# Reordering the setup of a fused transformer kernel: x by quarters, weights in another order, constants prepared inside the first feed-forward

**Trace summary.** The page is one execution under the profiler, slowest core; times in us unless marked ns, Lnnn a source line. Parts: engine busy times, 40 slices in busy tenths (PEclk is TensorE's granted clock), DMA queues, the critical chain, the costliest instruction groups (busy, mean ns, idle before and its releaser), DMA issues. The chain is left out here.

```text
span 2462.9 us, 56322 instructions
## 1 busy us (share of the span) xinstructions
PE 2116.9 (86%) x23398; PEld 1565.7 (64%) x23398; DVE 1809.3 (73%) x2815; ACT 1462.6 (59%) x2389; POOL 1058.3 (43%) x800
## 2 busy tenths in 40 slices
PE   2799999998989868999868999999989997597968
PEld 1566666666666645555536667676666664495758
DVE  3688888888888646777727888888888884563556
ACT  0477776766666515666546776766666674363635
POOL 4665555545555210000035565655555450550245
PEclk8799999999999968999979999999999998698979
DMA  7000000079999995000000000000000003121122
GB/s 151 1 2 1 2 2 2 1 78 105 111 137 129 126 127 51 2 2 2 2 1 1 2 2 2 2 2 2 2 2 2 1 2 76 54 66 37 35 75 80
DMA packets 211376, 90.91 MB, mean 37 GB/s; under 512 B 79700, under 2 KB 206721, under 8 KB 210996
## 3 DMA queue, kind: packets, MB, share of 16 engines
q1 hardware_dynamic: 202596, 72.27, 24.5%
q0 software_dynamic: 6080, 11.76, 1.5%
q10 hardware_dynamic: 2448, 3.28, 0.6%
HBM read 24.31 MB, written 63.41 MB: 36 GB/s over the span
## 5 line engine op out<-in xcount | busy, mean ns | idle before, releaser
L490 POOL TENSOR_TENSOR work<-work,rot_tables 128x512 f32<-128x512 f32 x256 | 382.6, 1515 | 317.3 <-ACT work L594 317.3
L498 POOL TENSOR_TENSOR work<-work 128x1024 f32<-128x1024 f32 x128 | 304.8, 2381 | 283.6 <-DVE work L924 278.4
L941 DVE TENSOR_TENSOR work<-work,small 128x1024 f32<-128x1024 f32 x128 | 234.4, 1833 | 56.6 <-ACT small L608 50.1
L924 DVE TENSOR_TENSOR work<-work,rot_tables 128x1024 f32<-128x1024 f32 x128 | 219.3, 1713 | 11.6 <-ACT work L594 11.6
L1081 DVE TENSOR_REDUCE small<-psum 128x4 f32<-128x1024 f32 x128 | 156.6, 1223 | 90.3 <-PE psum L1582 88.5
L1482 PE MATMUL psum<-centered,ffn_w 128*128 128x256 f32 x768 | 191.2, 401 | 3.0 <-DVE centered L985 2.9
L705 ACT ACTIVATE work<-psum 128x1024 f32<-128x1024 f32 x128 | 131.0, 1024 | 88.7 <-PE psum L1582 88.4
L1323 PE MATMUL psum<-qkv_w_hi,h_hi 128*128 128x512 f32 x384 | 180.0, 469 | 2.2 <-ACT work L594 2.2
L1420 PE MATMUL psum<-work 64*128 64x128 f32 (+1 forms) x2048 | 178.9, 304 | 0.0
L1482 PEld LDWEIGHTS psum<-centered,ffn_w 128*128 128x128 f32 x768 | 146.0, 197 | 31.2 <-DVE centered L985 4.4
L1453 PE MATMUL psum<-work,v 128*32 128x192 f32 (+1 forms) x4096 | 164.8, 302 | 0.0
(11 more groups left out here) (279 smaller groups left out, 5266.1 us busy)
## 6 DMA issues: line engine op xcount, KB each, us to landing
h_area<-mean_weights SPq DMA_DIRECT2D x24, 2048.0 KB
tile_x<-h_area SPq DMA_DIRECT2D x39, 128.5 KB, 2.1
stage<-in_consts ACTq DMA_DIRECT2D x1, 2817.0 KB, 12.0
tile_x<-h_area SPq DMA_DIRECT2D x39, 64.5 KB, 1.8
work<-in_x SPq DMA_DIRECT2D x4, 512.0 KB, 27.2
expert_w<-in_ew SPq DMA_DIRECT2D x1, 2048.0 KB, 8.4
expert_w<-in_ew SPq DMA_DIRECT2D x8, 256.0 KB, 6.6
work<-y_tokens SPq DMA_DIRECT2D x4, 512.0 KB, 6.1
```

The source lines that it names most:

```text
L490: last = pool.tensor_tensor(b[:, :, :, o_], a[:, :, :, i_], tab[:, l, 1, t, :, o_].unsqueeze(2).to_broadcast([P, 2, HEADS, 32]), ALU.mult)
L498: pool.tensor_tensor(rC[:, t, :], rC[:, t, :], rB[:, t, :], ALU.add).then_inc(f_sum, 1)
L924: dve.tensor_tensor(g(rC[:, t, :]), g(rA[:, t, :]), tab[:, l, 0, t, :, :].unsqueeze(2).to_broadcast([P, 2, HEADS, DH]), ALU.mult)\
L941: dve.tensor_tensor(c_, c_, sm[0][:, 96 + 16 * t:112 + 16 * t].unsqueeze(2).to_broadcast([P, 16, DH]), ALU.mult).then_inc(f_nrm, 1)
```

**Old kernel.**

| what | value |
|---|---|
| time, median of 3 runs | 2474.99 us (2468.91 to 2475.39) |
| the profiled execution: time, span | 2465.03 us, 2462.9 us |
| busy, share of the span | PE 86%, DVE 73%, ACT 59%, POOL 43% |
| before the first TensorE work | 32.99 us |
| x copied by DVE (L879) | 37.65 us to 42.52 us |
| attention's constants on DVE (L884 to L893) | 42.90 to 49.95 us |
| foldings and splits of the ffn weights on DVE (L897, L858, L859, L900) | 49.95 to 57.2 us |
| DMA, mean busy share of the 16 engines, 0 to 32 us, 32 to 44 us, from 44 us | 1.14, 0.92, 0.00 |
| granted TensorE clock, 0 to 32 us, 32 to 44 us, 44 to 65 us, 65 to 100 us, 100 to 140 us | 1.00, 0.89, 0.50, 0.71, 0.91 |

**Computes.**

```python
x = L0_attn_x
x = x + 0.5 * _L0_ffn_ref(_layernorm(x), ...)     # two macaron layers: local attention and gated ffn
x = x + _L0_attn_ref(_layernorm(x), ...)          # 16 heads, alibi
x = x + 0.5 * _L0_ffn_ref(_layernorm(x), ...)     # the same weights again
x = x + 0.5 * _L1_ffn_ref(_layernorm(x), ...)     # 8 experts, one per token
x = x + _L1_attn_ref(_layernorm(x), ...)          # linear attention
x = x + 0.5 * _L1_ffn_ref(_layernorm(x), ...)
```

```python
def _layer(x, wqkv, qs, ksc, wo, lg, lb, w1, b1, w2, b2):
    h = shift_token(x)
    q, k, v = jnp.split(h @ wqkv, 3, axis=-1)
    q = l2norm(q) * qs; k = l2norm(k) * ksc
    q, k = rotary_xpos(q, k)
    x = x + local_attention(q, k, v) @ wo
    h = shift_token(x)
    h = (h - mu) / jnp.sqrt(var + 1e-05) * lg + lb
    a, g = jnp.split(h @ w1 + b1, 2, axis=-1)
    return x + (a * gelu(g)) @ w2 + b2
```

**Change tried.** x is waited for by quarters, and TensorE waits for the identity matrix alone before its transposes. ScalarE instead of VectorE copies the transposed x. The loads of wqkv and w1 go ahead of those of wo and w2, which get a semaphore of their own that is waited for at item 1. The 12 loads of q and k scales become 6. The small loads of `ffn` (ln_b, ln_g, b2, b1) go ahead of the others. VectorE's foldings and splits stand inside the steps of `ffn(0)`: qkv_split(0) and b1_added at item -2, w1_folded and qkv_split(1) at item -1, the attention's weights and rows at item 0. An unused copy of the router and the identity is dropped.

```diff
+        N_C = 4 + 6
+        N_W = 3
+        N_WO = HEADS + HC
+        N_FIRST = 15
+        N_SMALL = 11
...
             for q in range(4):
-                sp.dma_start(xin[:, 8 * q:8 * q + 8, :], x_t[:, 8 * q:8 * q + 8, :]).then_inc(x_loaded, 16)
+                sp.dma_start(xin[:, 8 * q:8 * q + 8, :], x_t[:, 8 * q:8 * q + 8, :]).then_inc(x_loaded[q], 16)
             sp.wait_ge(ready, 4)
             for l in range(DEPTH):
                 sp.dma_start(raw_qkv[:, l, :], io["wqkv"][l]).then_inc(w_loaded, 16)
+                for g in range(2):
+                    a = o2 - o1 + g * HC * P
+                    sp.dma_start(rest[l][:, a:a + HID], io["w1"][l][:, g * HID:(g + 1) * HID]).then_inc(w_loaded, 16)
+            for l in range(DEPTH):
...
+                if f == 0:
+                    for q in range(8):
+                        act.wait_ge(xT_ready, q + 1)
+                        act.activation(X[:, 2 * q:2 * q + 2, :].rearrange("p s t -> p (s t)"), R[q // 4][:, q % 4, :], ACT.Copy)\
+                            .then_inc(xT_sb, 1)
...
+                    if i == 1:
+                        act.wait_ge(fold, 2)
...
-            for q in range(8):
-                dve.wait_ge(xT_ready, q + 1)
-                dve.tensor_copy(X[:, 2 * q:2 * q + 2, :].rearrange("p s t -> p (s t)"), R[q // 4][:, q % 4, :])\
-                    .then_inc(xT_sb, 1)
-            dve.wait_ge(small_loaded, 16 * N_SMALL)
-            link(dve.tensor_copy(wr_eye[:, 0:NE], wr[:, :]))
-            link(dve.tensor_copy(wr_eye[:, NE:NE + P], eye[:, :]))
...
+            def qkv_split(l):
+                dve.wait_ge(w_loaded, 16 * N_W * DEPTH)
+                link(split(qw_hi[:, l, :], qw_lo[:, l, :], raw_qkv[:, l, :]))
+
+            def b1_added():
+                for l in range(DEPTH):
+                    dve.wait_ge(lbw, l + 1)
+                    last = dve.tensor_tensor(b1[:, l, :], b1[:, l, :], R[0][:, l, 0:2 * HC], ALU.add)
+                    if l < DEPTH - 1:
+                        link(last)
+                last.then_inc(fold, 1)
+                dve.wait_ge(fold, 1)
+
+            def w1_folded():
+                for l in range(DEPTH):
+                    w1r = rest[l][:, o2 - o1:o3 - o1]
+                    link(dve.tensor_scalar(w1r, w1r, lng[:, l:l + 1], None, ALU.mult))
+
+            def attn_weights():
+                dve.wait_ge(small_loaded, 16 * N_SMALL)
+                link(dve.tensor_scalar(raw_qk[:, 0:4 * P], raw_qk[:, 0:4 * P], float(ADH) ** -0.5, None, ALU.mult))
+                link(split(aw_hi[:, :], aw_lo[:, :], raw_qk[:, :]))
...
+                last = dve.tensor_copy(qk_vals[:, g, :], part(name + "_vals"))
+                if g == 1:
+                    last.then_inc(fold, 1)
+                    dve.wait_ge(fold, 2)
...
+                    if i == 0:
+                        attn_weights()
                     if pre:
                         x_center(n)
+                    if i == -2:
+                        qkv_split(0)
+                        b1_added()
+                    if i == -1:
+                        w1_folded()
+                        qkv_split(1)
+                    if i == 0:
+                        attn_rows(0)
                     if new:
                         qk_norm(i, 0)
...
+                    if i == 0:
+                        attn_rows(1)
...
-            pe.wait_ge(c_loaded, 16 * N_C)
+            pe.wait_ge(eye_loaded, 16)
...
-            pe.wait_ge(w_loaded, 16 * N_W * DEPTH)
-            pe.wait_ge(small_loaded, 16 * N_SMALL)
             pe.wait_ge(xT_sb, 8)
...
+            def b1_products():
+                pe.wait_ge(w_loaded, 16 * N_W * DEPTH)
+                pe.wait_ge(first_loaded, 16 * N_FIRST)
...
+                    if i == -1:
+                        b1_products()
+                    if i == 0:
+                        pe.wait_ge(fold, 1)
+                    if i == 1:
+                        pe.wait_ge(fold, 2)
+                        pe.wait_ge(wo_loaded, 16 * N_WO * DEPTH)
```

More of the change, by code:

```diff
@@ L192, in build @@
         wr = sb("router", [P, NE])
-        wr_eye = sb("router_eye", [P, NE + P])
         br = sb("router_bias", [P, NE])
@@ L286, in build @@
         x_done = sem("x_done")
-        x_loaded, w_loaded, small_loaded, c_loaded = sem("x_loaded"), sem("w_loaded"), sem("small_loaded"), sem("c_loaded")
+        x_loaded, w_loaded, small_loaded, c_loaded = [sem(f"x_loaded{q}") for q in range(4)], sem("w_loaded"), sem("small_loaded"), sem("c_loaded")
+        eye_loaded, wo_loaded, first_loaded = sem("eye_loaded"), sem("wo_loaded"), sem("first_loaded")
         ready, xT_ready, xT_sb = sem("ready"), sem("xT_ready"), sem("xT_sb")
@@ L355, in build @@
         block_ = ctx.enter_context(nc.Block())
-        N_C = 5 + 12
-        N_W = 6 + HEADS
-        N_SMALL = 26
+        N_C = 4 + 6
[3 more added lines that the diff above has]
+        N_SMALL = 11
         N_EW = 2 * NE + 2
@@ L376, in _ @@
                     sp.dma_start(r[32 * q:32 * q + 32, 2 * g * P:(2 * g + 2) * P].rearrange("p (z n) -> p z n", z=2),
[L377 to L380, removed]
+                                 io["wo"][l][h * DH:(h + 1) * DH, :].rearrange("(z p) n -> p z n", z=2)).then_inc(wo_loaded, 16)
                 for c in range(HC):
@@ L383, in _ @@
                     a = o3 - o1 + c * P
-                    sp.dma_start(r[0:n, a:a + P], io["w2"][l][c * P:c * P + n, :]).then_inc(w_loaded, 16)
+                    sp.dma_start(r[0:n, a:a + P], io["w2"][l][c * P:c * P + n, :]).then_inc(wo_loaded, 16)
             sp.wait_ge(x_done, 1)
@@ L430, in _, with load_first, load @@
             moe(1)
+        def load_first(eng):
+            n = 0
+            def load(dst, src):
+                nonlocal n
+                n += 1
+                eng.dma_start(dst, src, allow_slow_non_contiguous=True).then_inc(first_loaded, 16)
+            load(lnb[:, :], io["ln_b"].rearrange("l p -> p l"))
+            load(lng[:, :], io["ln_g"].rearrange("l p -> p l"))
+            load(b2[:, :], io["b2"].rearrange("l p -> p l"))
+            for l in range(DEPTH):
+                for g in range(2):
+                    for c in range(HC):
+                        m = min(P, HID - c * P)
+                        load(b1[0:m, l, g * HC + c:g * HC + c + 1],
+                             io["b1"][l, g * HID + c * P:g * HID + c * P + m].rearrange("(p a) -> p a", a=1))
+            assert n == N_FIRST, n
         def load_small(eng):
@@ L449, in load_small @@
             load(lb_[:, :], io["proj_b"].rearrange("(p a) -> p a", a=1))
[L450 to L458, removed]
             load(wr[:, :], io["wr"])
@@ L470, in _ @@
             pool.wait_ge(ready, 4)
+            load_first(pool)
             load_small(pool)
@@ L822, in load @@
                 act.dma_start(dst, src, allow_slow_non_contiguous=True).then_inc(c_loaded, 16)
-            load(eye[:, :], const("eye"))
+            act.dma_start(eye[:, :], const("eye")).then_inc(eye_loaded, 16)
             load(stage[:, :], io["consts"][:, 0:N_STAGE])
+            for g, name in enumerate(("q_scale", "k_scale")):
+                load(scl[:, :, g, 0, :], io[name].partition_broadcast(P))
+                for s_ in range(2):
+                    a_, b_ = 32 * s_, 32 - 32 * s_
+                    load(scl[:, :, g, 1, a_:a_ + 32], io[name][:, b_:b_ + 32].partition_broadcast(P))
             load(lo_q[:, :], const("lo_q"))
@@ L828, in _ @@
             load(block[:, :], const("block"))
[L829 to L835, removed]
             act.wait_ge(ready, 11)
-            act.wait_ge(xT_sb, 8)
             ffn(0)
@@ L875, in _, with attn_rows @@
                             scl[:, l, g, c, :].unsqueeze(1).to_broadcast([P, TILES, DH]), ALU.mult))
-            for q in range(8):
-                dve.wait_ge(xT_ready, q + 1)
-                dve.tensor_copy(X[:, 2 * q:2 * q + 2, :].rearrange("p s t -> p (s t)"), R[q // 4][:, q % 4, :])\
-                    .then_inc(xT_sb, 1)
-            dve.wait_ge(small_loaded, 16 * N_SMALL)
-            link(dve.tensor_copy(wr_eye[:, 0:NE], wr[:, :]))
-            link(dve.tensor_copy(wr_eye[:, NE:NE + P], eye[:, :]))
-            link(dve.tensor_scalar(raw_qk[:, 0:4 * P], raw_qk[:, 0:4 * P], float(ADH) ** -0.5, None, ALU.mult))
-            link(split(aw_hi[:, :], aw_lo[:, :], raw_qk[:, :]))
-            for g, (name, scale) in enumerate((("q", float(ADH) ** -0.5), ("k", 1.0))):
+            def qkv_split(l):
[10 more added lines that the diff above has]
+            def w1_folded():
+                for l in range(DEPTH):
+                    w1r = rest[l][:, o2 - o1:o3 - o1]
[4 more added lines that the diff above has]
+                link(split(aw_hi[:, :], aw_lo[:, :], raw_qk[:, :]))
+            def attn_rows(g):
+                name, scale = (("q", float(ADH) ** -0.5), ("k", 1.0))[g]
                 link(dve.scalar_tensor_tensor(out=col_rows[:, g, :], in0=bias_rows[:, g, :], scalar=scale,
```

(21 more changed lines are left out.)

**Effect.** New time over old: 0.9955, so close to no change.

The changed kernel took 2458.45 us (median of 13 runs, 2454.28 to 2464.36), the kernel before 2468.26 us (13 runs, 2462.53 to 2475.39). The ratio is 0.9955, with a 95% interval of 0.9944 to 0.9967: 0.45% faster, 9.8 us by the medians. The profiled execution has a span of 2458.0 us, against 2462.9 us before.

A forecast was written before the change was run, and what follows sets the result against it. One chain was taken to bound the kernel where the change acts, with no engine full. A start 15.3 us earlier less a 2.8 us charge gained 12.5 us: 2474.99 - 12.5 = 2462.5 us, range 2454 to 2471.

The forecast's parts named there:

- The start: Item 0's first qkv product: forecast at 49.7 us instead of 64.99 us, 15.3 us earlier.
- the last quarter of x: Setup, ahead of the transposes: left landing at 33 us, with x complete near 35.5 us.
- the weights were there: Setup: up and qkv weights loaded at 41 us, where the last weight landed at 43.79 us before.
- the charge for the constants inside item 0: VectorE in item 0: 7 us of attention constants, partly absorbed by waits of 2.31 and 0.79 us, charged 2.8 us.
- TensorE waits for the last constant at item 1: Item 1: ScalarE and PE wait for fold 2, included in the 2.8 us charge.
- the later stages only shifted: Stages after the setup and first items: shifted only, with no gain or loss of their own.

**Why the prediction was right about the time, and where its sum was wrong.**

**The main cause.** The setup was one chain of work on VectorE, and the largest lasting part of the gain is that x's eight copies (4.87 us) left that chain for ScalarE. The traces were compared at VectorE's first cosine product of item 15, the last sequence of the first layer in the pipelined first feed-forward (item k is sequence k's pass). There the changed kernel leads the kernel before by 8.8 us; it measured 2458.45 us against 2468.26 us. With every folding and constant put back in front and only the copies on ScalarE (with quarters and the new order of loads), the lead was 7.1 us; with the copies put back on VectorE in that same kernel it was 0.5 us. With only the copies put back in the changed kernel it was 4.0 us. So the copies are worth 6.6 us in one pair and 4.8 us in the other. 4.1 and 3.0 us of that were there at item 1's first product; the rest came in the next stretch, together with a higher granted clock.

The visible feature of the change, some 14 us of foldings and constants moved behind the first norms, added only 1.7 us on top of the copies (3.5 us where VectorE copies x). That is a sum of two moves of opposite sign: with the foldings and bias products moved and the constants left ahead the lead was 12.2 us, 5.1 us more than with all ahead, and moving the constants too took 3.5 us of it back. These leads are read in one trace of each kernel. From item 2's first product to item 15 all eight traces took 322.7 to 322.9 us, but the first product's start varies by 1.4 us between traces with the same work ahead of it, and the whole times do not separate most of these kernels.

**The start was forecast well.** The prediction was that the first qkv product would come at 49.7 us, 15.3 us earlier, because the folding would leave the front and the weights and bias products would set the start. It came at 49.97 us, 15.0 us earlier. Single terms were off: the last quarter of x was still late, with x complete at 37.85 and not 35.5 us, and the weights were there at 41.95 and not 41 us. The first did not set the start, since TensorE still waited 0.55 us for the weights; the second cost about 1 us.

**The step that failed is the charge for the constants inside item 0.** The prediction charged 2.8 us for 7 us of constants, since VectorE had waits there that would absorb the rest. The stretch from item 0's first qkv product to item 1's took 27.43 us instead of 19.36 us, so the charge is 8.1 us. With the constants left out of the computation, and with them TensorE's wait for the last of them, it took 19.19 us again, which shows that these are all of it. The traces show what the charge left out:

- VectorE's operations there run beside GpSimd's long products. The same four operations took 4.67 us beside GpSimd's work and 2.15 us in the same item once GpSimd was idle; all constants took 11.0 us and not 7.05 us. GpSimd was slowed in part too: its pair of products behind the first constants took 3.18 us, and 2.47 us in the kernel without the constants, while the product after it took the same 3.2 us in both. The Trainium skill, page "SBUF — State Buffer", section "SBUF: two separate sides", says that VectorE and GpSimd share a port pair that, for the VectorE operations it lists, one instruction holds whole while the other waits; the trace agrees: the operation that took 2.38 us and not 0.68 us started beside GpSimd's product and ended at 68.01 us, 0.55 us after it.
- TensorE waits for the last constant at item 1, ahead of the transposes of item 0's q and k. The prediction named this wait and gave it no price of its own. In the changed kernel the norms that the transposes need were done at 73.27 us, and TensorE went on at 75.50 us, when the last constant was ready. TensorE reads these constants first at 869.8 us.
- Moving the constants behind both norms, where they took 8.3 us, did not help: item 1 started at 80.12 us instead of 77.40 us. The norms were done at 69.91 us there, and TensorE waited until 78.22 us for the last constant alone. No kernel moved that wait, so how the 8.1 us divide between the wait, the constants' length and the copy of the turned k that VectorE makes behind them stays open. Ahead of the first norm the constants cost 4.6 us, since VectorE was idle there for part of the time, waiting for x and the weights. With the constants there item 1 started at 74.26 us, 3.1 us earlier than in the changed kernel.

**What came back.** The prediction had the later stages only shifted, and one of them was not. By these numbers the gain at item 1 was 7.0 us and not the 12.5 us of the prediction, which should have made the time some 5 us worse than forecast. By item 15 it was 8.8 us. Between item 1's first product and item 2's, the mean granted clock of TensorE was 0.88 after the change and 0.73 before, and the stretch took 25.56 us instead of 27.43 us. The other six kernels lie the same way: 25.0 and 25.1 us at 0.90, and 26.4, 26.4, 27.2 and 27.6 us at 0.73 or 0.74. That the clock makes the difference is read from these rows; no kernel isolated it, and what sets it well or badly in this stretch stays open.

**The end.** The trace's lead is 8.2 us at the last rotation of the second feed-forward (2021.59 us before, 2013.37 us after), so the middle of the kernel only shifts, as forecast. At the end of the two profiled spans it is 4.9 us, while the medians differ by 9.8 us. Executions of one kernel spread by 10 to 13 us, and the 1 us between 8.8 and 9.8 us is not resolved. The forecast gain of 12.5 us lies within the interval of the ratio (8 to 14 us), but the trace shows that its sum was too high. The forecast of 2462.5 us was also taken from a first median of 2474.99 us, which was 6.7 us above the median of 13 runs; the gain is thus the fairer comparison. That the time came so near the forecast is in part luck: the charge was 5.3 us too low, the clock gave some 2 us back, and the kernel before had been taken 6.7 us too slow.

**What to carry to other kernels.**

Before work is moved off a front, find which engine's chain makes that front, and first try giving a piece of it to an engine that is idle there: here 4.9 us of copies on idle ScalarE brought more than 14 us of work pushed into the pipeline. Judge each piece of work by itself: of the pieces moved here the foldings gained 5.1 us and the constants lost 3.5 us. Work put into a pipeline's first items costs its full duration unless its engine has idle time just there, and more if it shares ports with a busy neighbour; price it with the durations beside that neighbour. Look also at who waits for the moved work, and where: here TensorE waited at item 1 for constants that it reads 790 us later. Waiting for them only where they are read is the next thing to try; no run here did. Judge a setup change some items into the steady loop, not at the first product: 15.0 us at the first product were 8.8 us at item 15.

**What the runs showed of the hardware.**

VectorE's element-wise operations slowed by 1.2 to 3.5 times beside GpSimd's (0.43 to 0.50 us and 0.68 to 2.38 us for the two extremes of one group). GpSimd's spans, which are rough, changed less evenly against the kernel without the constants: a pair of products 2.47 to 3.18 us, a cast 0.39 to 0.86 us, a product 3.21 to 3.20 us, a subtraction 1.58 to 0.78 us.

ScalarE copied a 128x512 f32 tile from PSUM in 0.60 us, and VectorE eight of them in 4.87 us, 0.61 us each: for this copy it does not matter which engine has it.

Waiting for x by quarters did not give an early last quarter. The quarters were turned at 5.90, 17.22, 26.80 and 35.25 us, while a load of constants of 2817 KB shared the DMA engines; the last was later than the whole of x before (32.99 us). Other loads were reordered too, and which of these moves delayed it is not shown.

The granted clock in the table of stretches is not the whole truth early in an execution. In the changed kernel the stretch before the first feed-forward reads 1.00:

```profile
34.00:50.00 16.00, 11.44 (x41) 8.79 (x41) 6.23 (x11) 2.92 (x6) 4.27 (x4) 1.00 0.51 136
```

but the two matmuls of the mean at 37.90 us took 1.22 us, just as in the kernel before at 57.24 us, where the clock reads 0.50, and the pair at 56.94 us took 0.60 us. The durations are those of the lower level. The Trainium skill, page "TensorE: Matmul & The Clock Gate", section "Seeing it yourself", warns that the clock's trace events have been seen to be unreliable and should be cross-checked; the trace agrees.
